# A fused two-layer kernel: the last attention tile in other PSUM banks, unread products at the start, activation tables loaded by hand, and the last residual store moved

## What was changed

- The last attention tile's transposed reciprocals, its last head pair's attended product and its output projection use PSUM banks 0, 1 and 2 where they shared banks 6 and 7; its reciprocals are transposed ahead of the last attended product, and its multiply is split in two, three head pairs and one.
- TensorE multiplies unread data at the start (34 and 8 products, `keep_busy`), before the identity and the input weights have landed; the eight products ahead of the last output projection go.
- ScalarE's tables are loaded by explicit instructions: one set at the start that serves copy, exponential and logarithm, then SiLU and exponential in turn. The second group's convolution SiLUs move ahead of the first chunk.
- VectorE computes log(1 + u) with a shorter correction, and the second group's first taps stand between its links.
- The last residual store moves from the end of the weight loads to behind two of eight down weights and two gate weights; the three down weights that were issued with the first two come after it.
- The zero fill of the down weights' padding moves from GpSimd to ScalarE, and both weight parts of the first expert are split before the slot tile.

```diff
...
         s_cbf = sem("bf16_constants")
+        s_warm = sem("warm_set")
         s_pool0 = sem("pool_constants")
...
+        def inv_bank(i):
+            return 6 + (i + 1) % 2 if i < TT - 1 else 0
+
+        def out_bank(i):
+            return 6 + i % 2 if i < TT - 1 else 2
+
+        def attended_bank(m):
+            return 6 + (m // PAIRS) % 2 if m < STEPS - 1 else 1
+
         def score_row(u):
...
             sp.wait_ge(s_sc, TT * HEADS)
-            below_v = 2 * QB * T // (IB * D)
-            for e in range(below_v):
+            for e in range(2):
                 sp.dma_start(ew2[:, e, 0:(IB - 1) * D], m_w2[:, e]).then_inc(s_e2, 16)
-            sp.wait_ge(s_zT, TT)
+            sp.wait_ge(s_zT, TT + 1)
             for e in range(early_w3, below_k):
                 sp.dma_start(ew3[:, e], m_w3[:, e]).then_inc(s_e13, 16)
+            sp.wait_ge(s_x3, TT)
+            sp.dma_start(out[(TT - 1) * P:T, :], x[:, TT - 1, :]).then_inc(s_out, 16)
             sp.wait_ge(s_pv, TT * HEADS // 2)
-            for e in range(below_v, E):
+            for e in range(2, E):
                 sp.dma_start(ew2[:, e, 0:(IB - 1) * D], m_w2[:, e]).then_inc(s_e2, 16)
...
                          m_w2t).then_inc(s_e2, 16)
-            sp.wait_ge(s_x3, TT)
-            sp.dma_start(out[(TT - 1) * P:T, :], x[:, TT - 1, :]).then_inc(s_out, 16)
...
+            def route_rstd(t):
+                pool.wait_ge(s_var, GROUPS * PH_MOE + t + 1)
+                nc.gpsimd.tensor_tensor(rstd[:, t:t + 1], veps[:, t:t + 1], mhalf[:, t:t + 1],
+                                        ALU.pow).then_inc(s_rstd, 1)
+                pool.wait_ge(s_rstd, GROUPS * PH_MOE + t + 1)
+
             pool.wait_ge(s_padded, (E + 1) * 16)
...
                         split_queries((i + 1) * HEADS // 2 + pair)
+                if i == TT:
+                    route_rstd(TT - 1)
                 if i >= 2:
...
                             in_=slot_rows[:, t, :], in_offset=None).then_inc(s_scat, 16)
-                if 1 <= i <= TT:
-                    t = i - 1
-                    pool.wait_ge(s_var, GROUPS * PH_MOE + t + 1)
-                    nc.gpsimd.tensor_tensor(rstd[:, t:t + 1], veps[:, t:t + 1], mhalf[:, t:t + 1],
-                                            ALU.pow).then_inc(s_rstd, 1)
-                    pool.wait_ge(s_rstd, GROUPS * PH_MOE + t + 1)
-                if i == TT + 1:
-                    pool.wait_ge(s_pv, TT * HEADS // 2)
-                    nc.gpsimd.memset(mid[ILAST:P, :].rearrange("p (e r) -> p e r", e=E)[:, :, (IB - 1) * D:],
-                                     0.0).then_inc(s_w2pad, 1)
+                if 1 <= i < TT:
+                    route_rstd(i - 1)
                 if i + 1 < TT:
...
             act.dma_start(small[:, :], small_in).then_inc(s_small, 16)
-            act.wait_ge(s_pool0, 2)
-            nc.scalar.activation(psums[:, 0:1], mhalf[:, 0:1], ACT.Copy)
+            nc.scalar.preload_act_table_set("natural_log_exp_and_others")
             act.wait_ge(s_small, 16)
...
                 projected(q)
+            nc.scalar.preload_act_table(ACT.Silu)
             convolved(0, 0)
             convolved(0, 1)
-            for q in range(2 * CONV_BLOCKS, len(IN_FILLS)):
-                projected(q)
+            for pair in range(2):
+                for q in range(2 * CONV_BLOCKS + 2 * pair, 2 * CONV_BLOCKS + 2 * pair + 2):
+                    projected(q)
+                convolved(1, pair)
+            nc.scalar.preload_act_table(ACT.Exp)
             def squares(c):
...
             chunk(1)
-            convolved(1, 0)
-            convolved(1, 1)
             act.wait_ge(s_ffnw, 32)
...
                     ffn_w2_hi(c - GT)
+            nc.scalar.preload_act_table(ACT.Silu)
             squares(TT - 1)
...
                     act_hi(q)
+            nc.scalar.preload_act_table(ACT.Exp)
             feature_major(PH_FAC, 0)
...
                     act.wait_ge(s_zT, i)
-                nc.scalar.copy(inv_rows, ps[:, 6 + (i + 1) % 2, :]).then_inc(s_inv, 1)
+                nc.scalar.copy(inv_rows, ps[:, inv_bank(i), :]).then_inc(s_inv, 1)
...
                     probs_feature_major(2 * m - 2)
-                if rel == 2 and 1 <= i <= TT:
+                if rel == 2 and 1 <= i < TT:
                     reciprocal_rows(i - 1)
+                if m == STEPS + 1:
+                    reciprocal_rows(TT - 1)
                 if rel == 0 and i >= 2:
...
                     second_exp(i - 2)
+                if m == STEPS + 1:
+                    act.wait_ge(s_pv, TT * HEADS // 2)
+                    nc.scalar.activation(mid[ILAST:P, :].rearrange("p (e r) -> p e r", e=E)[:, :, (IB - 1) * D:],
+                                         mhalf[ILAST:P, 0:1].unsqueeze(2).broadcast_to([P - ILAST, E, D]),
+                                         ACT.Copy, scale=0.0).then_inc(s_w2pad, 1)
...
+            nc.scalar.preload_act_table(ACT.Silu)
             act.wait_ge(s_eid, 1)
...
+            V.memset(ident_b[:, :], 1.0)
+            V.memset(neg_s[:, :], 1.0).then_inc(s_warm, 1)
             first_stats(0)
...
                 V.tensor_copy(sums_r[:, n, :], m)
+            dve.wait_ge(s_proj, 1)
             V.tensor_copy(ident_b[:, :], ident)
...
-            def convolve(g, pair):
+            def convolve(g, pair, taps=range(TAPS - 1)):
...
                 before = (g * 2 + pair) * 6
-                for k in range(TAPS - 1):
+                for k in taps:
                     for c in (2 * pair, 2 * pair + 1):
...
                                    ALU.min).then_inc(s_dtv, 1)
+            convolve(1, 0, taps=(0,))
+
+
             dve.wait_ge(s_dta, 1)
             V.tensor_scalar(dts[4], dts[3], 1.0, None, ALU.add).then_inc(s_dtv, 1)
+            convolve(1, 0, taps=(1,))
             dve.wait_ge(s_dtv, 2)
-            link(V.tensor_scalar(dts[7], dts[4], -1.0, None, ALU.add))
-            link(V.tensor_scalar(dts[8], dts[7], 0.0, None, ALU.is_equal))
-            link(V.tensor_tensor(dts[7], dts[7], dts[8], ALU.add))
-            link(V.reciprocal(dts[9], dts[7]))
+            link(V.scalar_tensor_tensor(dts_t[:, 112:128], dts_t[:, 64:80], -1.0, dts_t[:, 48:64], ALU.add,
+                                        ALU.subtract))
             dve.wait_ge(s_dta, 3)
-            link(V.tensor_tensor(dts[9], dts[9], dts[5], ALU.mult))
-            link(V.tensor_tensor(dts[9], dts[9], dts[8], ALU.add))
-            link(V.tensor_tensor(dts[9], dts[9], dts[3], ALU.mult))
+            link(V.tensor_tensor(dts[9], dts[5], dts[7], ALU.subtract))
             V.scalar_tensor_tensor(dts_t[:, 0:16], dts_t[:, 96:112], 0.0, dts_t[:, 144:160], ALU.max,
...
                             ALU.subtract).then_inc(s_dtv, 1)
-            convolve(1, 0)
+            convolve(1, 0, taps=(2,))
             convolve(1, 1)
...
+            def last_normalised():
+                dve.wait_ge(s_inv, TT)
+                dve.wait_ge(s_ao, TT - 1)
+                for c, m in ((slice(0, (QB - 1) * P), STEPS - 2), (slice((QB - 1) * P, QB * P), STEPS - 1)):
+                    dve.wait_ge(s_pv, m + 1)
+                    V.tensor_tensor(zT.rearrange("p a b -> p (a b)")[:, c], ps[:, attended_bank(m), c],
+                                    inv_rows[:, c], ALU.mult).then_inc(s_zT, 1)
+
             def add_attention(i):
                 dve.wait_ge(s_ao, i + 1)
-                V.tensor_tensor(x[:, i, :], x[:, i, :], ps[:, 6 + i % 2, 0:D], ALU.add).then_inc(s_x3, 1)
+                V.tensor_tensor(x[:, i, :], x[:, i, :], ps[:, out_bank(i), 0:D], ALU.add).then_inc(s_x3, 1)
...
                     reciprocals(i - 1)
-                if rel == 2 and 1 <= i <= TT:
+                if rel == 2 and 1 <= i < TT:
                     attended_normalised(i - 1)
+                if m == STEPS + 1:
+                    last_normalised()
                 if rel == 3 and 1 <= i <= TT:
...
             e = expert_of(0)
-            weights_lo(0, 0, e)
+            for w in range(2):
+                weights_lo(0, w, e)
             expert_xT(0, 0)
-            weights_lo(0, 1, e)
             expert_xT(1, 1)
...
             DT_TILES = {4: (0, 1, 2), 5: (3, 4, 5), 6: (6, 7)}
+            pe.wait_ge(s_warm, 1)
+            keep_busy(34, 7)
             pe.wait_ge(s_ident, 16)
             transposes(PH_MIX, 0)
+            keep_busy(8, 7)
             pe.wait_ge(s_win, 16)
...
                         n = 2 * pair + h
-                        last = mm(ps[h * DH:(h + 1) * DH, 6 + i % 2, pair * P:(pair + 1) * P],
+                        last = mm(ps[h * DH:(h + 1) * DH, attended_bank(m), pair * P:(pair + 1) * P],
                                   v_sb[:, j, n * DH:(n + 1) * DH], pT[(2 * m + h) % 4][:, j * P:(j + 1) * P],
...
                 pe.wait_ge(s_pinv, i + 1)
-                if i >= 1:
+                if i == TT - 1:
+                    pe.wait_ge(s_pr, TT * HEADS)
+                elif i >= 1:
```

(19 more changed lines are left out.)

## What the kernel has to compute

```python
x = L0_attn_hidden_states                                # [1, 1024, 256]
x = x + _L0_attn_ref(_layernorm(x), ...)                 # mixer: W_in, conv (4 taps) + silu,
                                                         # dt = softplus(dt + dt_bias), ssd by chunks of 128, W_out, SwiGLU
x = x + _L0_ffn_ref(_layernorm(x), factors, bias)        # sum over 8 factors / sqrt(8)
x = x + _L1_attn_ref(_layernorm(x), W_Q, W_K, W_V, W_O)  # causal attention, softmax
x = x + _L1_ffn_ref(_layernorm(x), gate_w, w1, w3, w2)   # top 2 of 8 experts, 704 wide

# in the expert block
probs = softmax(x @ gate_w.T); topk_vals, topk_idx = top_k(probs, 2)
a = silu(einsum('th,eih->tei', x, w1)) * einsum('th,eih->tei', x, w3)
out = einsum('te,teh->th', combine, einsum('tei,ehi->teh', a, w2))
```

## Where the time went without the edit

| what | us |
|---|---|
| median of 3 runs | 549.06 (548.47 to 549.16) |
| the profiled execution | 547.62 |
| its span in the trace | 545.8 |
| TensorE busy | 504.6 (92%) |
| VectorE busy | 353.1 (65%) |
| ScalarE busy | 280.0 (51%) |
| GpSimd busy | 184.3 (34%) |

### One profiled run, no edit

One profiled execution on the slowest core, in us unless ns is written; L12 is line 12 of the kernel. 1 busy time (PEld: TensorE's weight loads), 2 busy tenths in 40 slices (PEclk: granted clock), 3 DMA queues, 4 the chain that ended last, 5 costly groups with the idle time before them and its releaser, 6 DMA issues.

```text
span 545.8 us, 9944 instructions
## 1 busy us (share of the span) xinstructions
PE 504.6 (92%) x3273; PEld 414.8 (76%) x3274; DVE 353.1 (65%) x861; ACT 280.0 (51%) x523; POOL 184.3 (34%) x236
## 2 busy tenths in 40 slices
PE   3997989998989999989999998778999999999994
PEld 2556978887968877767778787557888888888883
DVE  5885879547466346656767675555677777777761
ACT  2597553316122266657556563035666666666651
POOL 3026629984032023432223110310433333333332
PEclk9998999999999999999999999979999999999998
DMA  8999001000010049200000005940222222222211
GB/s 329 401 338 307 1 18 61 1 0 1 2 38 1 0 185 417 85 31 21 11 32 12 21 21 194 412 119 22 39 37 27 35 39 39 39 39 39 29 16 24
DMA packets 25813, 47.47 MB, mean 87 GB/s; under 512 B 2224, under 2 KB 21168, under 8 KB 25392
## 3 DMA queue, kind: packets, MB, share of 16 engines
q1 hardware_dynamic: 21408, 41.76, 21.6%
q0 software_dynamic: 4080, 5.15, 6.6%
q10 hardware_dynamic: 288, 0.08, 0.1%
HBM read 32.01 MB, written 14.98 MB: 86 GB/s over the span
## 4 chain that ended last, share of the span: by engine, by line
PE 83%; ACT 5%; DVE 5%; DMA 3%; issue 2%; SPq 1%; POOL 1%; POOLq 0%; ACTq 0%; DVEq 0%
PE ps L1783 16%; PE ps L1803 11%; PE ps L1570 8%; PE ps L1675 6%; PE ps L1660 6%; PE ps L1690 6%; PE ps L1465 4%; PE ps L1633 4%; PE ps L1599 4%; PE ps L1791 3%; PE ps L1709 2%; DMA out<-rows 2%; PE ps L1637 2%; PE ps L1654 1%; PE ps L1552 1%
## 5 line engine op out<-in xcount | busy, mean ns | idle before, releaser
L1783 PE MATMUL ps<-split,xsT 128*128 128x512 f32 (+1 forms) x414 | 95.7, 385 | 1.0 <-DVE split L1372 1.0
L1783 PEld LDWEIGHTS ps<-split,xsT 128*128 128x128 f32 x414 | 76.5, 192 | 13.5 <-issue 1.2
L1372 DVE TENSOR_TENSOR split<-early,split 128x1408 fp32r<-128x1408 f32 x46 | 72.8, 1622 | 10.9 <-ACT split L850 10.5
L1803 PE MATMUL ps<-mid,work 128*128 x276 | 63.4, 379 | 0.8 <-ACT work L839 0.8
L616 POOL TENSOR_TENSOR rstd<-mhalf 128x1 f32<-128x1 f32 x23 | 21.7, 942 | 123.2 <-ACT work L846 123.2
L850 ACT CAST split<-early 128x1408 fp32r x46 | 62.6, 1365 | 0.9 <-issue 0.9
L1224 DVE TENSOR_REDUCE nmax<-ps 128x1 f32<-128x128 f32 (+7 forms) x64 | 45.5, 752 | 21.2 <-PE ps L1660 20.9
L1803 PEld LDWEIGHTS ps<-mid,work 128*128 128x128 f32 x276 | 52.0, 190 | 7.0 <-issue 1.1
L1354 DVE TENSOR_TENSOR work<-work,ps 128x704 f32<-128x704 f32 x23 | 20.4, 888 | 44.4 <-PE ps L1783 44.4
L835 ACT ACTIVATE work<-ps 128x704 f32<-128x704 f32 x22 | 16.8, 762 | 48.4 <-PE ps L1783 48.4
L617 POOL DMA_INDIRECT out<-work,slot_i x23 | 35.8, 1557 | 4.1 <-issue 1.8
(11 more groups left out here) (260 smaller groups left out, 1131.2 us busy)
## 6 DMA issues: line engine op xcount, KB each, us to landing
early<-m_w SPq DMA_DIRECT2D x16, 704.0 KB, 9.8
expert_in<-pad SPq DMA_DIRECT2D x8, 1040.0 KB, 12.5
mid<-m_w SPq DMA_DIRECT2D x8, 640.0 KB, 9.0
work<-expert_in SPq DMA_DIRECT2D x23, 130.0 KB, 2.9
early<-factors SPq DMA_DIRECT2D x1, 2048.0 KB, 11.3
early<-wq SPq DMA_DIRECT2D x1, 2048.0 KB, 15.7
mid<-f_w SPq DMA_DIRECT2D x1, 2048.0 KB, 20.1
rows<-x_in SPq DMA_DIRECT2D x4, 256.0 KB, 3.7
```

The costliest lines, as they stand in the source:

```text
L1372: V.tensor_tensor(lo, expert_w(e, w), hi.bitcast(F32), ALU.subtract).then_inc(s_wlo[w], 1)
L1783: last = mm(up_flat[:, c0:c1], xsT[px][b][:, k, :], split_w[pw][:, k, c0:c1], start=(k == 0 and px == pw), stop=(k == KD - 1 and px == 1))
L1803: last = mm(ps[:, 6, 0:D], eaT[:, b, c, :], we[:, c, :], start=(c == 0), stop=(c == IB - 1))
```

## Measured

Faster: a run takes 0.94% less time than it did.

| | us |
|---|---|
| before, median of 4 runs | 548.76 (548.43 to 549.16) |
| after, median of 4 runs | 542.39 (540.79 to 544.66) |
| ratio | 0.9906, 95% interval 0.9882 to 0.9930 |
| the profiled execution after | 544.66, its span 542.8 |

The kernel became 6.4 us faster. The profiled execution is the slowest of the four, 3.0 us of span ahead of the one before. Its mean granted clock is 0.980, against 0.982, 0.986 and 0.989 in those of 543.08, 541.71 and 540.79 us; but when the same kernel ran four times more, 0.980 stood beside 543.61 us and 0.986 beside 543.59, so that the clock is not shown to be what sets them apart.

The account below looks back on a forecast made before the run. Two stretches count, the way in and last attention tile to first expert tile; between them TensorE is busy and merely shifts. 4 + 1.5 + 1.5 = 7 us, so 549.1 - 7 = 542 us; predicted 542.0, range 537.5 to 546.5.

Parts of the forecast that it names:

- The three terms: Gains on the way in (4 us), at the attention's end (1.5 us) and from there to the first expert tile (1.5 us).
- TensorE's pace at the start: First eight projection records run at nearly half pace; unread products ahead should save about 4 us on these and the next four.
- The way in: Start up to the mixer's steady chunk loop: earlier projections, dropped table loads and a shorter vector chain, overlapping, save 4 us.
- the rival of a start 5 us later: First chunk, held behind taps and SiLUs, starts 5 us later, TensorE's clock falls, scatter no sooner: 551 us; slower 0.06.
- three dropped loads: On the way in, three of ScalarE's table loads fall away, 3.8 us, counted within the 4 us credited there.
- The end of the attention: Behind the last attended product, banks of its own for the last tile save about 1.5 us of transposes, copy and multiply.
- The way to the experts: Last attention tile to first expert tile: residual store lands about 9 us sooner, little shows behind the scatter; 1.5 us credited.

## Review

### Why the prediction was right, and which steps were not

The prediction said 542.0 us, a gain of 7; measured were 542.39 and 6.4, and 4.8 when the same kernel was measured again (543.60 beside 548.36). The total is right and so is its main cause; the other terms are not, and that the sum comes so close is in part luck. The three terms were 4, 1.5 and 1.5 us; in the trace of the changed kernel they read 4.1, 2.8 and -4.0, together 2.9. That trace is of the slowest of four executions, and no trace shows the 3.4 us more that the median has.

**The main cause of the gain: TensorE's pace at the start.** The prediction held that the first projections run at nearly half pace and that unread products ahead of them save about 4 us. In the time it is so: with the products as the only change to the old kernel the time fell from 548.26 to 544.34 us, 3.9 us, and the whole change without them took 547.63, no different from the kernel before (ratio 0.9992, 0.9973 to 1.0011). The row that shows it: eight projection records take 5.88 us without and 3.67 us with the products. That is 2.2 us, and the transposes ahead of them, 1.33 us where they took 1.96, give another 0.6. The next eight records, of which the prediction also wanted a part, take 3.44 us in both. So the traces show 2.8 of the 3.9 us; the rest has no place in them.

**The way in, 4 us in all: right in size, wrong in its reason.** The prediction expected VectorE's taps and ScalarE to hold up the first chunk, so that it would start later than before, with the gain coming back because the loop no longer stops. The first chunk's copy in fact started at 39.17 where it had started at 39.44, so the rival of a start 5 us later did not come about either. ScalarE did set the start, as the chain says from 29.08 to 40.15, but the late start appears only without the unread products (42.5). Nor was the new order needed: with the old order and all its table loads, the products moved the first and the second chunk's square sums by 2.8 us. What order and tables add to that is small: 1.3 us at the second chunk's square sums beside the products (4.1 against 2.8), and 0.6 us without them. The prediction's three dropped loads are there (six before 60 us in the old trace, three in the new), but two of them had run beside the projections; the chain lost one, and the two that it keeps cost the 1.28 us that the prediction took. The Trainium skill, "ScalarE: Activation LUTs", section "What ACT_TABLE_LOAD costs", gives about 1,283 ns for the load and about 1,380 ns more for a drain. The trace agrees with the first; the load at 30.36 starts 0.02 us behind the instruction before it and the SiLU 1.30 us behind the load's start, with no room for the second.

**The end of the attention, 1.5 us: too low.** The lead grows from 4.1 to 6.9 us up to the last tile's multiply, 2.8 us; in the changed kernel without the unread products it grows by the same 2.8, from 0.6 to 3.4. The prediction counted the transposes and the copy behind the last product; it left out that the previous tile's routing counts also moved behind that product. In the old chain that routing and its counts hold the product from 339.22 to 340.98, 1.8 us; in the new one it follows the transposes at once.

**The way to the experts, another 1.5 us: wrong.** The prediction expected the store to land about 9 us sooner with little of that showing, since the slot tile waits for its scatter. The store landed 13 us sooner (348.0 at the latest against 361.0), and its place is worth much: with five down weights ahead in both kernels the time was 545.58 us with the store behind all weights and 540.87 with it early, 4.7 us, the intervals of the two ratios apart. As the change has it, with two down weights ahead, 2.0 us of that showed (543.60 against 545.58, with overlapping intervals), and the stage as a whole gave lead back: 7.5 us at the last scatter, 2.9 at the first slot tile. The prediction priced only the store's own move and not the three down weights that moved behind it. With only two in hand while SyncE waits for the multiply, the transfers fell to 11 GB/s and some 6 us later to 203 from about 420; they ended later behind the multiply, and the slot tile's load ran beside what was left of them: 6.89 us, where in the kernel before TensorE had begun 2.1 us after its issue. With five down weights ahead and the store left early, the gaps closed, the load landed in 4.1 us and the kernel took 540.87 us, 1.5 less than the 542.39 of the changed kernel and 2.7 less than its 543.60.

**The load does not wait for its queue.** The same load from ScalarE's queue was issued at 353.78, and TensorE could use the tile at 360.40; the time did not improve (544.61). The Trainium skill, "DMA: Bandwidth & Descriptors", section "Issuing engines are not separate DMA queues", says that transfers of all issuing engines run on the same 16 engines and interleave; by that rule nothing was to be had, and the trace agrees with its 6.6 us.

**What stays open.** How the gain beyond the products divides. In the traces TensorE reaches the first up product at 363.05 with the products alone and with the whole change, so that there the rest of the change is worth nothing; by the times it has ratio 0.9906 or 0.9914 against 0.9926, with overlapping intervals. With five down weights ahead it is clear: 540.87 us against 544.34 for the products alone, 3.5 us, with intervals apart (0.9847 to 0.9893, 0.9898 to 0.9954). That order, tables and banks win nothing without the products is in line with this: that kernel led by 4.0 us at the last scatter and had lost all of it at the slot tile, whose load took 6.8 us. A run with the old banks was not made. Nor is it shown why the last transfers are slow: the padding rows, 512 KB issued last at 344.48, landed 16.3 us later, and from 354.8 to 361.0 the engines were busy for 0.87 of the time and moved 164 GB/s.

### What to carry to other kernels

Look at the pace of the first products that count, not only at busy time: work that nobody reads, done while the first inputs were on their way, bought 3.9 us here. When a small transfer is moved ahead of large ones, see what the queue still has in hand while the issuing engine waits; here a queue that ran dry gave gain back, and the later end of the large ones delayed the next small load. A lead that a trace shows at one point has to be followed to the end of the next stage before it is counted.

### What the runs showed of the hardware

The page shows nine tenths of the clock or more at the start in both kernels, and the granted clock of 11.3 to 17.0 us reads 1.00 in the kernel before, while its projection records there take 0.735 us each, and 0.43 later. So that column does not show what holds the first records back. The factor, 1.7, is that of the up records below between a granted clock near the lower level and one of 1.00, which speaks for the lower level at the start; no row shows it there.

In the changed kernel TensorE does nothing from 354.8 to 361.0 and then works at a granted clock of 0.54, near the lower of its two levels (1.2 of 2.4 GHz): twelve up records take 4.78 us. With the gap closed, in the kernel with five down weights ahead, they take 2.79 at a granted clock of 1.00. Two stretches of the changed kernel, with the busy time of each engine, the granted clock, the DMA share and the rate:

```profile
354.80:361.00 6.20, 0.00 (x0) 0.00 (x0) 0.00 (x0) 0.00 (x0) 0.00 (x0) 0.71 0.87 164
361.00:368.20 7.20, 6.18 (x18) 4.71 (x19) 1.70 (x8) 0.75 (x3) 0.00 (x0) 0.54 0.15 39
```

A small VectorE operation took ten times as long beside a GpSimd fill: the 128x24 write of the tile table took 1.85 us in the kernel before, beside the 1.80 us fill of the padding, and 0.18 us in the changed kernel with that fill on ScalarE. The first two lines are of the timeline before, the line behind them is of that after:

```profile
355.22 1.85 DVE L1349 TENSOR_SCALAR region<-bias_sb 128x24 int32<-128x24 f32 x1
355.24 1.80 POOL L600 MEMSET mid<- 64x2048 f32 x1
```

```profile
348.30 0.18 DVE L1382 TENSOR_SCALAR region<-bias_sb 128x24 int32<-128x24 f32 x1
```

With the unread products as the only change, where the fill is still on GpSimd, the write took 1.85 us again.
